# Attention in a fused layer: the product with the values over eight key blocks instead of four, sixteen blocks of exponentials, and two weight loads issued later

## The chip, the core and the metric

The kernel runs on one core of a Trainium2 chip. The metric is device time in microseconds (us) of one execution. Engines: PE (matmuls, with PEld for its weight loads), DVE (vector), ACT (scalar), POOL (GpSimd) and SP, which issues the transfers. Each engine works through its own list of instructions in order; they meet at semaphores (`wait_ge` on one side, `then_inc` on the other).

## The reference

One layer of three parts, each with a layer norm before it and a residual after it, on 128 tokens of width 512:

```python
x = x + xattn(layernorm(x), ctx, ctx, Wq, Wk, Wv, Wo)      # 2048 keys, 32 query heads, 8 kv heads, head size 16
x = x + mamba2(layernorm(x), in_proj, conv, dt, D, norm, out_proj)  # 8 groups of 1024 channels
x = x + experts(layernorm(x), W_gate, W_e, b_e)            # 8 experts, top 2
# xattn, per head: softmax(q @ k.T / 4) @ v
```

## The kernel before, in words

**Attention** comes first and takes the 8 kv heads one after another. For one kv head the 4 query heads that share it are laid side by side: 4 x 128 = 512 columns. The 2048 keys are 16 blocks of 128. A query or key is split into three bf16 parts, and the six pairs of parts that matter are stacked along the contraction (96 rows, tile `kq`, three slots), so one bf16 matmul gives scores of nearly fp32 precision. For each head PE does four kinds of work:

- `rows` (L994): scores with the queries on the partitions, 8 times two matmuls of 512 columns. DVE takes the maximum of each pair (L685), 8 per head, and from them the row maxima (L688 to L695). They are worked out one head ahead.
- `maxima_to_rows` (L1004): four small matmuls that turn the maxima of the next head into two rows; ACT copies them (`take_maxima`, L482) under the stacked queries, so that the score matmul subtracts the maximum itself.
- `columns` (L1017): scores with the keys on the partitions, one matmul of 512 columns for each of the 16 blocks. ACT makes the exponential of each into a block of `pb` (L500). There are three PSUM banks for these; so column b waits until exponential b - 3 is done (L1014), the small matmuls of L1004 counting as one turn of the ring. ACT's copy of the maxima stands in ACT's list ahead of the exponential of block 15.
- `product` (L1028): values times exponentials in fp32, 32 columns wide, so that four key blocks run side by side in the four column strips of the array, into PSUM bank 6. The profile shows each fp32 matmul as two records. The four strips are added later (`combine`, L1097). ACT saves the bank when a head's product is complete (`save_pv`, L488); the save stands in ACT's list ahead of the exponential of block 2 of the next head.

The order on PE is written out by hand in `quarter`: a head is four quarters of four key blocks. In quarter `grp` PE does columns 4grp and 4grp + 1, a `rows` pair of the next head, a product, column 4grp + 2, another `rows` pair, column 4grp + 3. Before the change each quarter has a product of four blocks: grp 1 that of blocks 0 to 3, grp 2 that of 4 to 7, grp 3, after L1004, that of 8 to 11, and grp 0 of the next head that of 12 to 15. `pb` has eight blocks, so ACT waits at L499 for the product two groups back before it writes over a block. In the last head there are no `rows`; the parts of the output projection stand between the quarters.

**Transfers.** SP issues all of them. While head i runs, SP waits for the scores of an earlier head and then issues 12 small transfers (L288) that stack the keys and queries of a later head into its slot. Behind the stacks of heads 3 to 7 it issues one expert's weights each (`load_expert`, 1024 KB, L325); behind those of heads 3 and 4 also larger weights of the scan (L333, L335).

**The scan** (mamba2) follows: 8 groups, each with 64 fp32 matmuls by `wx` and 64 by `wg` (L1158), the output projection with `wo` (L1186), and smaller ones. Each of the three weights has one buffer of 2048 KB, which SP reloads when PE is done with it (`reload`, L356 to L370). Before the scan's first group SP issues the first `wo` (L354), the load of expert 0 and then, once PE is done with `wx` (L358), the `wx` of the second group (L359). The expert layer is last; five experts (3 to 7) are first wanted near the end of the scan (L592).

Of the kernel before, what the change touches and what calls it, by code (L numbers as in the profile page):

```python
# [26 lines left out]
ACT = mybir.ActivationFunctionType  # L27
# [3 lines left out]
DM = 512  # L31
KC = DM // P
# [3 lines left out]
KVH = 8  # L36
REP = 4
NKB = SK // P
KCOLS, QCOLS = SK, REP * P
SLOTS = 3  # L40
# [7 lines left out]
SCALE = float(HD) ** -0.5  # L48
# [4 lines left out]
def score_bank(s, b):  # L53

    return SBANKS[(b + 2 * s) % 3]
# [24 lines left out]
def build(nc, d):  # L80
    ctx = ExitStack()
    with ctx:
# [87 lines left out]
        def carve(arena, sizes):  # L170
            at, out = 0, []
            for n in sizes:
                out.append(arena[:, at:at + n])
                at += n
            assert at <= arena.shape[1], (at, arena.shape)
            return out

        woa_s, pvs_s, pb_s, _, ctx_s = carve(A, [KC * DM, KVH * 512, 8 * 512, 2048, 4 * KC * 512])  # L180
        ctxT = ctx_s.rearrange("p (t k n) -> p t k n", t=4, k=KC)
        woa = woa_s.rearrange("p (k n) -> p k n", k=KC)
        pvs = pvs_s.rearrange("p (h n) -> p h n", h=KVH)
        pb = pb_s.rearrange("p (b n) -> p b n", b=8)
        resid = pb_s[:, 0:KCOLS + QCOLS]

        (wq_s, wk_s, wv_s, sp_s, kq_s, vw_s) = carve(
# [77 lines left out]
        def _(sp):  # L265
# [58 lines left out]
            def load_expert(e, done):  # L324
                sp.dma_start(we[:, e], d["we"][e]).then_inc(done, 16)  # L325

            sp.wait_ge(v_psum, 4)
            for i in range(SLOTS, KVH):
                sp.wait_ge(scores, NKB * (i - 2))
                stack_q(i, ld_kq[i % SLOTS])  # L330
                stack_k(i, ld_kq[i % SLOTS])
                if i == SLOTS:
                    sp.dma_start(wc_v, d["wbc"][1]).then_inc(ld_wo, 16)  # L333
                if i == SLOTS + 1:
                    sp.dma_start(wx[:], d["wx"][0]).then_inc(ld_wx, 16)  # L335
                load_expert(i, ld_we)
            sp.wait_ge(proj_psum, 2)
            sp.dma_start(wg[:], d["wg"][0]).then_inc(ld_wg, 16)

# [16 lines left out]
            def reload(g, first=False, last=False):  # L356
# [8 lines left out]
                if not last:  # L365
# [3 lines left out]
                    sp.dma_start(wg[:], d["wg"][bass.ds(g + 1, 1)].rearrange("o p b k f -> (o p) b k f")  # L369
                                 ).then_inc(ld_wg, 16)  # L370

            load_expert(0, ld_we0)
            reload(0, first=True)
            with sp.Fori(1, NG - 1) as g:
# [11 lines left out]
        @block.gpsimd  # L386
        def _(pool):
            fills = [(be_raw[0:BROWS, :], 0.0), (neghalf, -0.5), (ones1, 1.0), (vw[:, :, :, HD:32], 1.0)]
            fills += [(kq[KROWS:KROWS + MROWS, s, 0:KCOLS], 1.0) for s in range(SLOTS)]
            def rstd_of(n):  # L390

                pool.wait_ge(ln_step, n * 4 + 3)
                pool.tensor_tensor(rstd, vareps, neghalf, ALU.pow).then_inc(rstd_ready, 1)

            for n, (what, value) in enumerate(fills):
                if n:
                    pool.wait_ge(const_set, n)
                if n == 2:
                    rstd_of(0)
                pool.memset(what, value).then_inc(const_set, 1)  # L400

            def v_slot(i, s):
                pool.tensor_copy(vw[:, s, :, 0:HD], vall[:, :, i, :]).then_inc(vslot_ready, 1)  # L403

            pool.wait_ge(v_copied, 4)
            for i in range(SLOTS):
                v_slot(i, i)
            for i in range(SLOTS, KVH):
                pool.wait_ge(pv_groups, 4 * (i - SLOTS) + 4)
                v_slot(i, i % SLOTS)  # L410
            rstd_of(1)

            def conv_params(n):

                pool.tensor_copy(cpar[:], par[:, bass.ds(n, 1), :].rearrange("p o (b c) -> p (o b) c", c=NPAR)
                                 ).then_inc(cpar_set, 1)

            pool.wait_ge(ld_par, 48)
            def skip_term(g, first=False):

                pool.wait_ge(silu_done, g * 2 + 6)
                if not first:
                    pool.wait_ge(yg_ready, g * 2)
                dcol = par[:, bass.ds(g + 2, 1), :].rearrange("p o (b c) -> p (o b) c", c=NPAR)[:, :, 5:6]
                pool.tensor_tensor(xd, xs, dcol.to_broadcast([P, GB, P]), ALU.mult).then_inc(xd_ready, 1)  # L425

            def weights_low(g, q):

                pool.wait_ge(woh_ready, g * 4 + (q + 1))
                pool.tensor_tensor(wo_l[:, 2 * q:2 * q + 2], wo_v[:, 2 * q:2 * q + 2],  # L430
                                   wo_h[:, 2 * q:2 * q + 2], ALU.subtract).then_inc(wol_ready, 1)

            def group_rstd(g):
                pool.wait_ge(gvar_ready, g + 1)
                pool.tensor_tensor(grstd, gvar, neghalf, ALU.pow).then_inc(grstd_ready, 1)

            def group(g, first=False):
                if not first:
                    weights_low(g - 1, 1)
                    pool.wait_ge(ywl_ready, g * 2)  # L440
                    weights_low(g - 1, 2)
                    weights_low(g - 1, 3)
                skip_term(g, first)
                if not first:
                    pool.wait_ge(conv_step, g * 24 + 72)
                conv_params(g + 3)
                if not first:
                    group_rstd(g - 1)
                weights_low(g, 0)

            group(0, first=True)
            group(1)
            with pool.Fori(2, NG - 1) as g:
                group(g)
            group(NG - 1)
            weights_low(NG - 1, 1)
            group_rstd(NG - 1)
            rstd_of(2)
# [3 lines left out]
        def _(act):  # L462
# [20 lines left out]
                               ps[KROWS:KROWS + MROWS, score_bank((s + 2) % SLOTS, NKB), :],  # L483
                               ACT.Copy).then_inc(m_copied, 1)

            def save_pv(i):
                act.wait_ge(pv_groups, i * 4 + 4)
                act.activation(pvs[:, bass.ds(i, 1)].rearrange("p o n -> p (o n)"), ps[:, 6, :],  # L488
                               ACT.Copy).then_inc(pv_saved, 1)

            def attend(i, s, first=False, last=False):
                for b in range(NKB):
                    if b == 2 and not first:
                        save_pv(i - 1)
                    if b == NKB - 1 and not last:
                        take_maxima(i + 1, (s + 1) % SLOTS)
                    act.wait_ge(scores, i * NKB + b + 1)
                    if not first or b >= 8:
                        act.wait_ge(pv_groups, i * 4 + b // 4 - 1)  # L499
                    act.activation(pb[:, b % 8], ps[:, score_bank(s, b), :], ACT.Exp, scale=SCALE).then_inc(probs, 1)  # L500

            take_maxima(0, 0)
            attend(0, 0, first=True)
# [1 line left out]
                for u in range(3):  # L505
                    attend(t * 3 + (1 + u), (1 + u) % SLOTS)
            attend(KVH - 1, (KVH - 1) % SLOTS, last=True)
            save_pv(KVH - 1)


            act.wait_ge(dt_step, 2)
# [419 lines left out]
        def _(pe):  # L931
# [85 lines left out]
                pe.matmul(ps[:, score_bank(s, b), :], kq[0:KROWS + MROWS, s, P * b:P * b + P],  # L1017
                          kq[0:KROWS + MROWS, s, KCOLS:], start=True, stop=True).then_inc(scores, 1)

            def product(i, s, grp):  # L1020

                pe.wait_ge(probs, i * NKB + 4 * grp + 4)
                if grp == 0:
                    pe.wait_ge(vslot_ready, i + 1)


                for j in range(4):
                    last = pe.matmul(ps[32 * j:32 * j + 32, 6, :], vw[:, s, 4 * grp + j], pb[:, (4 * grp + j) % 8],  # L1028
                                     start=grp == 0, stop=grp == 3, tile_position=(0, 32 * j))
                last.then_inc(pv_groups, 1)  # L1030

            def quarter(i, s, grp, turns=None, ahead=True, maxima=True):


                n, c = (i + 1, 2 * grp + 2) if grp < 3 else (i + 2, 0)
                slot = (s + (1 if grp < 3 else 2)) % SLOTS
                first = isinstance(i, int) and i == 0
                columns(i, s, 4 * grp, first)
                columns(i, s, 4 * grp + 1, first)
                if ahead:  # L1040
                    if grp == 3:
                        pe.wait_ge(ld_kq[slot], turns)
                    rows(n, slot, c)
                if grp in (1, 2):
                    product(i, s, grp - 1)
                elif grp == 0 and not first:
                    product(i - 1, (s + 2) % SLOTS, 3)
                columns(i, s, 4 * grp + 2, first)
                if ahead and grp < 3:
                    rows(n, slot, c + 1)  # L1050
                columns(i, s, 4 * grp + 3, first)
                if grp == 3 and maxima:
                    pe.wait_ge(probs, i * NKB + 14)
                    maxima_to_rows(i + 1, s)
                if grp == 3:
                    product(i, s, 2)
                if ahead and grp == 3:
                    rows(n, slot, c + 1)

# [70 lines left out]
            by_token(0)  # L1130
            quarter(i, s, 2, ahead=False)
            by_feature(0)
            quarter(i, s, 3, ahead=False, maxima=False)
            product(i, s, 3)
            pe.wait_ge(ld_woa, 16)
            project_attention(0)
            combine(1, (3,))
# [244 lines left out]
```

## Time and profile before

| | us |
|---|---|
| median of 3 runs | 410.48 |
| range of these runs | 409.35 to 411.05 |
| the profiled execution | 409.43 |
| its span | 407.6 |
| PE busy | 389.6 |
| DVE busy | 284.8 |
| ACT busy | 279.7 |
| POOL busy | 105.5 |

The profile is of one execution; times in its views count from the start of its span. The set-up and the first projections last until about 45 us, the heads of attention until about 153, the scan until about 350, the expert layer until the end. A busy share is a mean over stages, so the stretches are looked at one by one. PE's records overlap, since matmuls are pipelined; the spacing of their starts is the better measure. In the tile names `arena_a` holds `pb`, `pvs` and the context, `arena_b` holds `kq`, the values and more; `ps` is PSUM.

### The profile page before, as it was taken

To read this page: it belongs to the slowest core of one execution; us is meant where nothing else is said; L and a number is where in the kernel's file an instruction comes from. 1 tells how busy PE (TensorE), PEld (TensorE's weight loads), DVE (VectorE), ACT (ScalarE), POOL (GpSimd) and SP (SyncE) were. 2 spreads that over 40 slices of the span, in tenths; PEclk is the share of its full clock that TensorE was granted. 3 is DMA by queue.
4 is the path that set the end of the run, shared out by engine and by line. 5 is a ranking of instruction groups with operands and counts; after the bars stand their busy time and mean duration, and the time that the engine had idled before them with its cause. 6 is when DMAs were issued, how large, how long until landed. Compare 5 with 4: busy or idle time off the path is not lost.

```text
span 407.6 us, 7876 instructions
## 1 busy us (share of the span) xinstructions
PE 389.6 (96%) x2694; PEld 276.7 (68%) x2705; DVE 284.8 (70%) x585; ACT 279.7 (69%) x490; POOL 105.5 (26%) x76
## 2 busy tenths in 40 slices
PE   7999998999999979999999999999999999997996
PEld 2668422222232227998999898999989899964775
DVE  1658686888876125996875769587575948977992
ACT  1231586778778713678977888797887879989422
POOL 1600100000000000003734645373564537351000
PEclk9999999999999999999999999999999999999999
DMA  8813499884330000686596776769677674550000
GB/s 289 336 31 60 91 362 302 276 283 97 122 122 2 0 2 0 217 322 240 206 367 219 257 292 246 264 219 359 224 252 295 244 264 185 191 220 0 2 0 26
DMA packets 12156, 76.30 MB, mean 187 GB/s; under 512 B 3832, under 2 KB 5240, under 8 KB 7144
## 3 DMA queue, kind: packets, MB, share of 16 engines
q1 hardware_dynamic: 12136, 76.04, 52.7%
q8 instruction: 12, 0.20, 0.2%
q14 instruction: 8, 0.07, 0.1%
HBM read 71.74 MB, written 0.36 MB: 177 GB/s over the span
## 4 chain that ended last, share of the span: by engine, by line
PE 78%; ACT 7%; DVE 5%; DMA 5%; issue 2%; SPq 2%; ACTq 0%; POOL 0%
PE ps L1158 28%; PE ps L1186 9%; PE ps L1028 6%; PE ps L1286 6%; PE ps L994 5%; PE ps L1017 4%; PE ps L982 4%; PE ps L1251 3%; PE ps L949 3%; DMA arena_a<-in_ctx 2%; DMA wo<-in_wout 2%; SPq L288 2%; DVE small L685 2%; PE ps L1200 2%; ACT arena_a L500 1%
## 5 line engine op out<-in xcount | busy, mean ns | idle before, releaser
L685 DVE TENSOR_REDUCE small<-ps 128x1 f32<-128x1024 f32 x64 | 76.6, 1222 | 19.0 <-PE ps L994 17.2
L430 POOL TENSOR_TENSOR wo_low<-wo,wo_high 128x1024 fp32r<-128x1024 f32 x30 | 70.9, 2385 | 36.9 <-ACT wo_high L545 21.4
L500 ACT ACTIVATE arena_a<-ps 128x512 f32<-128x512 f32 x128 | 68.6, 601 | 17.2 <-PE ps L1017 16.3
L1158 PE MATMUL ps<-xT,wg 128*128 128x128 f32 x576 | 67.1, 275 | 0.0
L1158 PEld LDWEIGHTS ps<-xT,wg 128*128 128x128 f32 x576 | 65.7, 192 | 0.0
L1158 PE MATMUL ps<-xT,wx 128*128 128x128 f32 x512 | 59.2, 276 | 0.0
L1158 PEld LDWEIGHTS ps<-xT,wx 128*128 128x128 f32 x512 | 57.8, 192 | 1.2 <-issue 1.2
L761 DVE SCALAR_TENSOR_TENSOR arena_b<-ps,cpar,arena_b 128x127 f32<-128x127 f32 (+2 forms) x168 | 44.3, 339 | 2.9 <-ACT arena_b L521 2.6
L1017 PE MATMUL ps<-arena_b 98*128 98x512 bf16 x128 | 41.1, 382 | 2.6 <-ACT arena_b L482 0.7
L545 ACT ACTIVATE wo_high<-wo 128x1024 fp32r<-128x1024 f32 x32 | 31.9, 1044 | 14.3 <-DMA wo<-in_wout 14.3
L1017 PEld LDWEIGHTS ps<-arena_b 98*128 98x128 bf16 x128 | 11.9, 96 | 43.8 <-ACT arena_a L500 30.0
L994 PE MATMUL ps<-arena_b 96*128 96x512 bf16 x128 | 38.1, 380 | 1.6 <-DMA arena_b<-arena_b 1.6
L1028 PE MATMUL ps<-arena_a,arena_b 128*32 128x512 f32 x256 | 35.2, 604 | 0.1
L425 POOL TENSOR_TENSOR arena_b<-arena_b,par 128x1024 f32<-128x1024 f32 x8 | 15.3, 1915 | 50.5 <-ACT arena_b L526 50.5
L403 POOL COPY arena_b<-bc 128x256 f32<-128x256 f32 x8 | 3.1, 402 | 89.6 <-PE ps L1028 62.3
L869 DVE TENSOR_TENSOR arena_b<-arena_b 128x512 f32<-128x512 f32 x32 | 20.0, 685 | 8.9 <-ACT arena_b L571 8.9
L815 DVE SCALAR_TENSOR_TENSOR yw_low<-arena_b,cpar,yw_high 128x128 fp32r<-128x128 f32 x64 | 18.4, 347 | 9.6 <-ACT yw_high L553 9.6
L798 DVE TENSOR_TENSOR arena_b<-ps,arena_b 128x512 f32<-128x512 f32 x16 | 11.0, 687 | 17.9 <-ACT ps L601 16.9
L521 ACT ACTIVATE arena_b<-ps,cpar 128x128 f32<-128x128 f32 x56 | 20.9, 456 | 0.0
L761 DVE SCALAR_TENSOR_TENSOR arena_b<-ps,par,arena_b 128x127 f32<-128x127 f32 (+2 forms) x72 | 19.0, 340 | 2.0 <-ACT arena_b L521 1.9
L994 PEld LDWEIGHTS ps<-arena_b 96*128 96x128 bf16 x128 | 11.5, 98 | 12.9 <-issue 4.2
L553 ACT ACTIVATE yw_high<-arena_b,cpar 128x128 fp32r<-128x128 f32 x64 | 19.5, 387 | 0.0
(156 smaller groups left out, 595.3 us busy)
## 6 DMA issues: line engine op xcount, KB each, us to landing
wx<-in_wx SPq DMA_DIRECT2D x8, 2048.0 KB, 7.7
wg<-in_wg SPq DMA_DIRECT2D x8, 2048.0 KB, 7.7
wo<-in_wout SPq DMA_DIRECT2D x8, 2048.0 KB, 7.7
we<-in_we SPq DMA_DIRECT2D x8, 1024.0 KB, 10.4
arena_a<-in_ctx SPq DMA_DIRECT2D x3, 1024.0 KB, 11.9
arena_b<-arena_b SPq DMA_DIRECT2D x42, 64.0 KB, 2.4
wg<-in_wbc SPq DMA_DIRECT2D x1, 2048.0 KB, 12.9
wo<-in_wbc SPq DMA_DIRECT2D x1, 2048.0 KB, 9.5
```

What stands on the lines that cost most here:

```text
L430: pool.tensor_tensor(wo_l[:, 2 * q:2 * q + 2], wo_v[:, 2 * q:2 * q + 2], wo_h[:, 2 * q:2 * q + 2], ALU.subtract).then_inc(wol_ready, 1)
L500: act.activation(pb[:, b % 8], ps[:, score_bank(s, b), :], ACT.Exp, scale=SCALE).then_inc(probs, 1)
L521: act.activation(xs[:, HB * h + b], ps[:, banks + h, P * b:P * b + P], ACT.Identity, scale=cp[:, HB * h + b, 3:4], bias=cp[:, HB * h + b, ...
L545: act.activation(wo_h[:, 2 * q:2 * q + 2], wo_v[:, 2 * q:2 * q + 2], ACT.Copy).then_inc(woh_ready, 1)
L685: dve.tensor_reduce(mx[:, c:c + 1], ps[:, 2 * (c % 2):2 * (c % 2) + 2, :], AX.XY, ALU.max).then_inc(row_maxed, 1)
L761: dve.scalar_tensor_tensor(xs[:, b, late:], ps[:, banks + h, P * j:P * j + P - late], cp[:, b, k:k + 1], xs[:, b, late:], ALU.mult, ALU.ad ...
L994: last = pe.matmul(ps[:, 2 * (c % 2) + j, :], kq[0:KROWS, s, KCOLS + P * r:KCOLS + P * r + P], kq[0:KROWS, s, at:at + 512], start=True, st ...
L1017: pe.matmul(ps[:, score_bank(s, b), :], kq[0:KROWS + MROWS, s, P * b:P * b + P], kq[0:KROWS + MROWS, s, KCOLS:], start=True, stop=True).th ...
L1028: last = pe.matmul(ps[32 * j:32 * j + 32, 6, :], vw[:, s, 4 * grp + j], pb[:, (4 * grp + j) % 8], start=grp == 0, stop=grp == 3, tile_posi ...
L1158: last = pe.matmul(ps[:, banks + b // HB, P * (b % HB):P * (b % HB) + P], w[:, b, k], xT[:, k], start=k == 0, stop=k == KC - 1)
L1186: last = pe.matmul(ps[:, 6, :], (yw_l if n == 1 else yw_h)[:, b], (wo_l if n == 2 else wo_h)[:, b], start=n == 0 and b == 0, stop=n == 2 a ...
L1286: last = pe.matmul(ps[:, bank, cols], (x_l if n == 1 else x_h)[:, k], w, start=False, stop=n == 2 and k == KC - 1)
```

## The change

One head's product is issued twice, over eight key blocks each, instead of four times over four. The product of blocks 0 to 7 stands in quarter 2, where that of blocks 4 to 7 stood; the product of blocks 8 to 15 stands in quarter 0 of the next head, where that of blocks 12 to 15 stood. In the last head the second half stays two products of four. `pb` becomes a ring of sixteen blocks. Its last part lies where the first quarter of the context was and where experts 3 and 4 were loaded, so these two loads are no longer issued behind the stacks of heads 3 and 4 but after the first `wo` load, ahead of that of expert 0.

```diff
-        woa_s, pvs_s, pb_s, _, ctx_s = carve(A, [KC * DM, KVH * 512, 8 * 512, 2048, 4 * KC * 512])
+        woa_s, pvs_s, pb_s, ctx_s = carve(A, [KC * DM, KVH * 512, 12 * 512, 4 * KC * 512])
+        pb_s = A[:, KC * DM + KVH * 512:KC * DM + KVH * 512 + NKB * 512]
...
-        pb = pb_s.rearrange("p (b n) -> p b n", b=8)
+        pb = pb_s.rearrange("p (b n) -> p b n", b=NKB)
...
-                load_expert(i, ld_we)
+                if i > SLOTS + 1:
+                    load_expert(i, ld_we)
...
+            for e in (SLOTS, SLOTS + 1):
+                load_expert(e, ld_we)
             load_expert(0, ld_we0)
             reload(0, first=True)
...
-                pool.wait_ge(pv_groups, 4 * (i - SLOTS) + 4)
+                pool.wait_ge(pv_groups, 2 * (i - SLOTS) + 2)
...
-            def save_pv(i):
-                act.wait_ge(pv_groups, i * 4 + 4)
+            def save_pv(i, last=False):
+                act.wait_ge(pv_groups, i * 2 + (3 if last else 2))
...
-                    if not first or b >= 8:
-                        act.wait_ge(pv_groups, i * 4 + b // 4 - 1)
-                    act.activation(pb[:, b % 8], ps[:, score_bank(s, b), :], ACT.Exp, scale=SCALE).then_inc(probs, 1)
+                    if not first:
+                        act.wait_ge(pv_groups, i * 2 + b // 8 - 1)
+                    act.activation(pb[:, b], ps[:, score_bank(s, b), :], ACT.Exp, scale=SCALE).then_inc(probs, 1)
...
-            def product(i, s, grp):
-
-                pe.wait_ge(probs, i * NKB + 4 * grp + 4)
-                if grp == 0:
+            def product(i, s, lo, hi):
+
+                pe.wait_ge(probs, i * NKB + hi)
+                if lo == 0:
                     pe.wait_ge(vslot_ready, i + 1)
...
-                for j in range(4):
-                    last = pe.matmul(ps[32 * j:32 * j + 32, 6, :], vw[:, s, 4 * grp + j], pb[:, (4 * grp + j) % 8],
-                                     start=grp == 0, stop=grp == 3, tile_position=(0, 32 * j))
+                for b in range(lo, hi):
+                    j = b % 4
+                    last = pe.matmul(ps[32 * j:32 * j + 32, 6, :], vw[:, s, b], pb[:, b],
+                                     start=b < 4, stop=b >= NKB - 4, tile_position=(0, 32 * j))
                 last.then_inc(pv_groups, 1)
...
-                if grp in (1, 2):
-                    product(i, s, grp - 1)
+                if grp == 2:
+                    product(i, s, 0, 8)
                 elif grp == 0 and not first:
-                    product(i - 1, (s + 2) % SLOTS, 3)
+                    product(i - 1, (s + 2) % SLOTS, 8, NKB)
...
-                if grp == 3:
-                    product(i, s, 2)
+                if grp == 3 and last:
+                    product(i, s, 8, 12)
...
-            quarter(i, s, 3, ahead=False, maxima=False)
-            product(i, s, 3)
+            quarter(i, s, 3, ahead=False, maxima=False, last=True)
+            product(i, s, 12, NKB)
```

## Rows read from the trace of the kernel before

**Rows 1.** Busy time by stretch: us, PE, PEld, DVE, ACT, POOL (xcount), PEclk, DMA share, GB/s

```profile
45.00:68.00 23.00, 20.57 (x113) 6.20 (x114) 19.06 (x22) 17.47 (x33) 0.75 (x3) 1.00 0.87 269
...
93.10:105.40 12.30, 11.93 (x68) 3.51 (x68) 10.11 (x11) 9.64 (x19) 0.40 (x1) 1.00 0.49 129
...
194.00:218.00 24.00, 23.95 (x201) 22.18 (x201) 16.76 (x46) 19.63 (x36) 11.86 (x8) 1.00 0.70 254
```

**Rows 2.** Chain of waits, 80 to 106: start, us, what; shares first

```profile
by line: PE ps L1028 32.2%; PE ps L994 20.9%; PE ps L1017 16.3%; DVE small L685 14.3%; issue 5.7%; ACT arena_a L500 4.6%; PE ps L1004 3.8%; DVE small L693 2.1%; DVE small L695 2.0%; DVE small L688 2.0%; ACTq L488 0.5%; ACT arena_a L488 0.4%
...
93.17 0.22 PE ps L1004
...
95.38 0.43 PE ps L994 x2
...
103.09 0.45 PE ps L994 x2
...
105.48 0.22 PE ps L1004
```

**Rows 3.** Groups by line: busy, mean ns, idle before; then L1028's weight loads

```profile
L500 ACT ACTIVATE arena_a<-ps 128x512 f32<-128x512 f32 x128 | 68.6, 601 | 17.2 <-PE ps L1017 16.3
...
L1028 PEld LDWEIGHTS ps<-arena_a,arena_b x256: 106/109/110, 48.3 to 143.4; 128*32 128x32 f32 x128
```

**Rows 4.** Timeline of one head: start, us, engine, line, xcount, [idle before <-releaser]

```profile
93.59 0.59 ACT L482 ACTIVATE arena_b<-ps 2x512 bf16<-2x512 f32 x1
94.20 0.60 ACT L500 ACTIVATE arena_a<-ps 128x512 f32<-128x512 f32 x1
...
94.78 0.60 PE L1017 MATMUL ps<-arena_b 98*128 98x512 bf16 x2
...
95.74 0.16 PEld L1028 LDWEIGHTS ps<-arena_a,arena_b 128*32 128x32 f32 x8 [0.42 <-issue]
...
96.73 0.10 PEld L1017 LDWEIGHTS ps<-arena_b 98*128 98x128 bf16 x1 [0.84 <-issue]
...
96.98 0.60 ACT L488 ACTIVATE arena_a<-ps 128x512 f32 x1 [0.61 <-PE ps L1028]
...
97.47 2.06 ACT L500 ACTIVATE arena_a<-ps 128x512 f32<-128x512 f32 x4
...
98.11 0.10 PEld L1017 LDWEIGHTS ps<-arena_b 98*128 98x128 bf16 x1 [0.61 <-ACT arena_a L500]
...
99.87 0.39 PE L1017 MATMUL ps<-arena_b 98*128 98x512 bf16 x1
...
100.30 2.23 ACT L500 ACTIVATE arena_a<-ps 128x512 f32<-128x512 f32 x4 [0.76 <-PE ps L1017]
...
100.53 0.81 PE L1017 MATMUL ps<-arena_b 98*128 98x512 bf16 x3
...
101.70 1.06 PE L1028 MATMUL ps<-arena_a,arena_b 128*32 128x512 f32 x8
```

**Rows 5.** Chain of waits, whole span: 16 fp32 records in a row

```profile
18.73 6.87 PE ps L949 x16
```

**Rows 6.** Timeline at the end of head 1

```profile
67.55 0.60 PE L994 MATMUL ps<-arena_b 96*128 96x512 bf16 x2 [1.60 <-DMA arena_b<-arena_b]
```

**Rows 7.** Chain of waits, whole span: columns of the last head

```profile
134.78 0.54 PE ps L1017 x2
...
136.31 0.54 PE ps L1017 x2
```

**Rows 8.** Timeline of SP's issues: the second wx load

```profile
179.89 0.33 SPq L359 DMA_DIRECT2D wx<-in_wx  x1
```

**Rows 9.** Transfers, 174 to 194: GB/s in 40 slices; issues, KB, us to landing

```profile
GB/s 19 27 495 33 197 328 492 426 328 459 426 492 459 229 459 393 426 475 524 360 426 410 492 492 393 393 393 396 109 35 33 1 1 0 0 262 229 98 197 328
...
wx<-in_wx SPq DMA_DIRECT2D x1, 2048.0 KB, 10.5
```

**Rows 10.** Chain of waits, whole span: the second scan group's wx

```profile
193.76 7.34 PE ps L1158 x64
```

More of the change, by code:

```diff
@@ L507, in _ @@
             attend(KVH - 1, (KVH - 1) % SLOTS, last=True)
-            save_pv(KVH - 1)
+            save_pv(KVH - 1, last=True)
             act.wait_ge(dt_step, 2)
@@ L1018, in columns, with quarter @@
                           kq[0:KROWS + MROWS, s, KCOLS:], start=True, stop=True).then_inc(scores, 1)
-            def product(i, s, grp):
-                pe.wait_ge(probs, i * NKB + 4 * grp + 4)
-                if grp == 0:
+            def product(i, s, lo, hi):
+                pe.wait_ge(probs, i * NKB + hi)
+                if lo == 0:
                     pe.wait_ge(vslot_ready, i + 1)
-                for j in range(4):
-                    last = pe.matmul(ps[32 * j:32 * j + 32, 6, :], vw[:, s, 4 * grp + j], pb[:, (4 * grp + j) % 8],
-                                     start=grp == 0, stop=grp == 3, tile_position=(0, 32 * j))
+                for b in range(lo, hi):
+                    j = b % 4
+                    last = pe.matmul(ps[32 * j:32 * j + 32, 6, :], vw[:, s, b], pb[:, b],
+                                     start=b < 4, stop=b >= NKB - 4, tile_position=(0, 32 * j))
                 last.then_inc(pv_groups, 1)
-            def quarter(i, s, grp, turns=None, ahead=True, maxima=True):
+            def quarter(i, s, grp, turns=None, ahead=True, maxima=True, last=False):
                 n, c = (i + 1, 2 * grp + 2) if grp < 3 else (i + 2, 0)
```

## The prediction

> **What bounds the kernel now.** I read the stretches first. In one head's stretch PE is busy 11.93 of 12.30 us, DVE 10.11, ACT 9.64; in a scan group PE is busy 23.95 of 24.00; the granted clock is 1.00 throughout [rows 1]. So PE is nearest to its bound in both, but in attention ACT and DVE are close behind, and PE's busy time hides small waits. Then the chain of waits over two heads: it comes back to the same point, L1004, every 12.32 us (93.17 to 105.48), and by its shares it is no pure PE chain: L1028, the product, has 32%, but the maxima on DVE (L685) 14% and the exponentials on ACT 5% [rows 2]. The reader should see a ring: L1004, ACT's copy of the maxima, score columns, product, save, exponentials, columns, product, rows, DVE, L1004.
>
> Last the groups by line: ACT's exponential idles 17.2 us in all, and score columns (L1017) end 16.3 of it [rows 3]. Almost none ends on a product, so the ring of eight blocks costs nothing today, and a ring of sixteen gains nothing by itself.
>
> **Four products become two.** Times in this part are us after the L1004 start at 93.17, read from the timeline of one head [rows 4] unless said; "column b" is the score matmul of key block b, "exp b" its exponential.
>
> Units. Two bf16 matmuls of 512 columns take 0.43, so 0.22 each [rows 2]. A product of four blocks goes from its weight load at 95.74 to the next column at 96.73: 1.00, and it starts 0.31 after the last row matmul, 0.09 more than the 0.22 of a stream. Exponentials in a row come every (2.06 - 0.60)/3 = 0.48; from an exponential's start to a column that waited for it is 98.11 - 97.47 = 0.65; from a column to its exponential 100.30 - 99.87 = 0.43.
>
> A product of eight is not in the trace. Each four blocks are two passes of four matmuls. Lower end: passes follow each other as 512-column fp32 records with new weights do elsewhere, 6.87/16 = 0.43 [rows 5]: 1.00 + 2 x 0.43 = 1.86. Upper end: nothing is saved, 2.00. I take 1.86, since that row also loads new weights per record. The rest of PE's work is unchanged in count.
>
> (A rule speaks against 1.86. The Trainium skill, TensorE: Matmul & The Clock Gate, Part 3, "The mechanism", says that a weight load overlaps running matmuls only where the row group differs. The product's matmuls all use 128 rows, and a load is 0.106 to 0.110 [rows 3]. With one exposed load for each of the two added passes a product of eight would be about 2.07; at 12 of them on the path, 2.5 us more than my sum. The 0.43 of [rows 5], also 128 rows, shows no such gap; were the rule to hold, the third rival below would be the case.)
>
> Now the walk through one head.
> - The product after L1004 (blocks 8 to 11, 1.00) goes. PE could be 1.0 earlier, but column 1 needs exp 15, and exp 15 is behind ACT's copy of the maxima, which itself needs L1004: copy at 0.42, exp 15 at 1.03 (94.20), so column 1 at 1.68 against 1.83 before (94.78 plus 0.22). Only 0.15 is won; the removed product had been filling this wait.
> - The product at the head's start now takes blocks 8 to 15: it starts at 2.42 and ends at 4.28, where column 2 was at 3.56: 0.71 later. Queued behind it on PE are columns 2 to 5; on ACT the save (96.98) waits for its end, and exp 2 waits behind the save: 4.30 + 0.71 = 5.01, column 5 at 5.66.
> - The product of blocks 0 to 3 goes (1.09 with its lead). PE could reach column 6 at 5.66 + 0.65 = 6.31, but ACT now works without pause: exp 2 at 5.01, exp 6 four places later at 6.93, and column 9 needs exp 6: 7.58, against 7.79 before (100.53 plus two columns). Of 0.38 that would be left of the gain (1.09 - 0.71), 0.21 is kept.
> - The product at grp 2 (before at 8.53, now 8.32) takes blocks 0 to 7, to 10.18: 0.65 later than before. Behind it are column 10 and the last two row matmuls, and for these DVE waits, whose last maximum is on the chain to the next L1004 (rows at 103.09, L1004 at 105.48) [rows 2].
>
> So one head takes about 0.65 more: 12.97. With a product of 2.00 it would be 0.93, with 1.72 (four passes of 0.43, no lead or tail) 0.37.
>
> How many heads? Heads 2 to 6 run at this pitch: 5 x 0.65 = 3.25. In head 1 PE waits 1.60 at 67.55 for a transfer of stacked keys [rows 6]; what heads 0 and 1 lose (at most 2 x 0.65) fits in that. The transfer is issued upon head 0's last scores, so it could move with that head, 0 to 0.65; the DMA engines are 0.87 busy there [rows 1], so I take 0: the queue and not the issue sets it.
>
> The last head has no row matmuls and no DVE. Its first product adds 0.86. The product of blocks 0 to 3 goes, but column 7 needs exp 4, which is column 4 plus 0.43, and then 0.65: 1.08 after column 4, where the chain has 136.31 + 0.22 - 134.78 = 1.75 [rows 7]. That is 0.86 + 1.08 - 1.75 = 0.19 later. The product of blocks 0 to 7 adds 0.86. Its third group of four is split as before. Together 1.05.
>
> Attention: 3.25 + 1.05 = 4.3 us more.
>
> **The other edits.** ACT's, POOL's and SP's new thresholds on the product count: no wait of theirs gets longer than the walk has, 0. The weights of the values and the copy into their slots are read three heads apart, so POOL's copy has a head's time of cover, 0; without it, its 0.40 would stand before a product.
>
> **Two expert loads moved.** They leave SP's queue behind the stacks of heads 3 and 4. That gains nothing: the one transfer PE waits for [rows 6] is issued ahead of both. They now stand ahead of expert 0 and of the second wx load, which SP issues at 179.89 [rows 8], and all go through one hardware queue. The wx load lands 10.5 after its issue, at 190.4, and while it waits and runs the queue moves 197 to 524 GB/s, 411 in the mean of its 24 busy slices [rows 9]. Two more MB (2.10 million bytes) ahead of it take 5.1 us: landing at 195.5. PE wants it at 193.76 [rows 10], a margin of 3.4 today, so PE waits 1.7 us. Ends: 0, if the queue has room that I don't see; 3.0 at the 328 of its slower slices. I take 1.7, by the mean. PE is full after that [rows 1], so the wait stays. The small cs loads and the second wg load are queued behind it; both are wanted only behind its 64 matmuls of 7.34 us [rows 10]. Expert loads 3 and 4 themselves are used only after the scan.
>
> **Sum.** 4.3 + 1.7 = 6.0. The profiled execution took 409.43 (span 407.6 and 1.8 around it), so 415.4 on its own measure. The runs shown have the median 410.48, 1.05 above it, which would give 416.5; I take 416.0 between the two.
>
> **Rivals.**
> - *Fewer turns win.* PE is the bound throughout and each merged pair saves its lead and tail: 2.00 + 2 x 0.09 against 1.86 + 0.09, 0.23; in seven heads twice and in the last once, 15 x 0.23 = 3.5 us. For it: PE's 97% in [rows 1], the 32% of L1028. It decides from the point where column 1 and column 9 follow the row matmuls without waiting for ACT. Against it: exp 15 and exp 6 come too late by the times above. With the loads hidden: 405.9, faster. With the 1.7 wait of wx: 407.6, within 0.5%. Chances 0.07 and 0.08.
> - *The moved loads are hidden* and only attention grows: 409.43 + 4.3 = 413.7, or 414.3 on the middle measure. For it: the margin of 3.4 on wx. Against: the transfers stand in line there already. 0.20.
> - *A product of eight saves nothing* (2.00 or longer): 12 of them on the path at 0.14 add 1.7: 417.7. For it: the lead and tail of each group might be the weight loads and not the switch of kind. 0.10.
> - *My case*, 414.8 to 417.2: 0.55.
>
> **How the numbers follow.** Slower by over 0.5% (0.5% being about what a measurement of this kernel can tell from no change): 0.55 + 0.20 + 0.10 = 0.85; the same 0.08; faster 0.07. The range, 412.3 to 418.8, takes in both bounds of the product (5 x 0.28 and 2 x 0.14 above) and the wx wait from 0 to 3.0, and leaves out the two cases of the first rival and a little of the tails.
>
> **What would show it.** Right: L1004 every 13.0; a product piece of 1.86; ACT's save waiting 0.86 longer for L1028 in each head; column 9 (L1017) ended by ACT; PE's first L1158 on wx in the second scan group waiting for a transfer, some 1.7. Wrong: a pitch at or under 12.3, which would mean that ACT is not what column 1 and column 9 wait for; no DMA wait at the second wx load; a product of eight at 2.0 or 1.72. If head 1's transfer wait does not shrink, heads 0 and 1 cost too.

## The result, and the profile after

The changed kernel takes 417.27 us in the median of 4 runs (416.30 to 420.19), the kernel before on the same chip 410.42: the ratio is 1.0182, 95% interval 1.0125 to 1.0238. It is slower, by 6.9 us in the medians. The profiled execution took 416.30 (span 414.5) against 409.43 (407.6). The forecast was 416.0, in a range from 412.3 to 418.8. Two of the four executions had a mean granted clock under 1.00 (417.88 us at 0.995, 420.19 at 0.99), as some executions of every kernel here have, and took longer, so the steps below are read from the pitches and waits of one execution each and not from single times.

The two spans can be laid beside each other, cut at points that both have: the start of the small matmuls of the maxima (L1004 before, L1008 after; the later lines moved by 4 or 5), the residual after attention, and the first `wx` matmul of the second scan group.

| stretch, us | before | after | more |
|---|---|---|---|
| first PE instruction to the first L1004 | 43.17 | 43.98 | 0.81 |
| heads 0 and 1 | 24.16 | 23.90 | -0.26 |
| heads 2 to 6 | 61.66 | 65.21 | 3.55 |
| last head, to the residual | 22.32 | 23.38 | 1.06 |
| residual to `wx` of the second scan group | 41.20 | 42.91 | 1.71 |
| the rest | 213.95 | 213.94 | -0.01 |

Here is one head in the chain of waits of the changed kernel (start, us, what); it answers to [rows 2].

```profile
95.14 0.40 PE ps L1008 x4
...
96.18 0.61 ACT arena_a L504
96.83 0.39 PE ps L1021
97.22 0.43 PE ps L998 x2
97.65 1.90 PE ps L1033 x16
...
102.08 0.65 ACT arena_a L504
102.78 0.39 PE ps L1021
103.17 0.43 PE ps L998 x2
103.60 1.85 PE ps L1033 x16
105.45 0.32 PE ps L1021
105.78 0.45 PE ps L998 x2
106.25 1.23 DVE small L689
...
108.17 0.40 PE ps L1008 x4
```

The ring closes every 13.03 us instead of 12.32. Both products of eight (x16 records) are on it, and twice an ACT exponential (L504) stands in it right ahead of a score column (L1021): exponential 15 ahead of column 1 at 96.83, and exponential 6 ahead of column 9 at 102.78. Neither stood on the ring before; there the one exponential on it was exponential 2 ahead of column 5, as the chain before has it:

```profile
97.47 0.60 ACT arena_a L500
...
98.12 0.39 PE ps L1017
```

The timeline of the same head answers to [rows 4] (in brackets: idle time before, and who ended it).

```profile
95.46 0.60 PE L998 MATMUL ps<-arena_b 96*128 96x512 bf16 x2
95.56 0.59 ACT L486 ACTIVATE arena_b<-ps 2x512 bf16<-2x512 f32 x1
...
96.82 0.10 PEld L1021 LDWEIGHTS ps<-arena_b 98*128 98x128 bf16 x1 [0.45 <-ACT arena_a L504]
...
97.58 1.92 PE L1033 MATMUL ps<-arena_a,arena_b 128*32 128x512 f32 x16
...
99.43 0.10 PEld L1021 LDWEIGHTS ps<-arena_b 98*128 98x128 bf16 x1 [0.84 <-issue]
...
99.68 0.60 ACT L492 ACTIVATE arena_a<-ps 128x512 f32 x1 [1.80 <-PE ps L1033]
...
100.17 4.02 ACT L504 ACTIVATE arena_a<-ps 128x512 f32<-128x512 f32 x8
...
105.81 2.72 ACT L504 ACTIVATE arena_a<-ps 128x512 f32<-128x512 f32 x5 [1.62 <-PE ps L1021]
```

Three things to see. The row matmuls that follow the small matmuls now start at 95.46, 0.85 us earlier after L1008 than before, but column 1 starts 1.69 after L1008, where it was 1.84: of the 0.85 only 0.15 was kept, the rest went into waits for ACT. A product of eight takes 99.43 - 97.58 = 1.85 to the next column. And ACT runs eight exponentials without a pause (4.02) and then waits 1.62 for the column that stands behind the second product: it works in bursts between the products, and on the ring PE waits for it ahead of columns 1 and 9.

Then the transfers: the chain of waits around the second scan group, and PE's own wait there.

```profile
185.04 15.48 DMA wx<-in_wx
...
200.56 7.41 PE ps L1163 x64
```

```profile
PE ps L1163 <- DMA wx<-in_wx: 1.6, 1, 1.6
```

The second `wx` load takes 15.48 from issue to landing where it took 10.5 [rows 9], and PE waits 1.6 for it.

### The profile page after: what moved, and what is told of

It reads as the page before. It is cut to its first block, busy times and chain, and to the rows that moved or that the text cites. A ratio compares the mean times of both kernels' runs of the same rounds, so it can differ in the third digit from the quotient of the medians.

```text
span 414.5 us, 7879 instructions
## 1 busy us (share of the span) xinstructions
PE 392.1 (95%) x2705; PEld 278.7 (67%) x2705; DVE 284.1 (69%) x585; ACT 278.3 (67%) x490; POOL 105.4 (25%) x76
## 4 chain that ended last, share of the span: by engine, by line
PE 73%; ACT 9%; DMA 8%; issue 5%; DVE 4%; ACTq 0%; SPq 0%; POOL 0%; DVEq 0%
PE ps L1163 28%; PE ps L1191 9%; PE ps L1033 7%; PE ps L1291 6%; ACT arena_a L504 4%; DMA wx<-in_wx 4%; PE ps L998 3%; PE ps L986 3%; PE ps L1256 3%; PE ps L1021 3%; PE ps L953 3%; DMA arena_a<-in_ctx 2%; DVE small L689 2%; DMA wo<-in_wout 2%; PE ps L1205 1%
## 5 line engine op out<-in xcount | busy, mean ns | idle before, releaser
L504 ACT ACTIVATE arena_a<-ps 128x512 f32<-128x512 f32 x128 | 67.0, 614 | 15.1 <-PE ps L1021 14.4
L1021 PE MATMUL ps<-arena_b 98*128 98x512 bf16 x128 | 43.2, 383 | 6.3 <-ACT arena_b L486 2.7
L1021 PEld LDWEIGHTS ps<-arena_b 98*128 98x128 bf16 x128 | 12.0, 96 | 45.4 <-ACT arena_a L504 26.4
L1033 PE MATMUL ps<-arena_a,arena_b 128*32 128x512 f32 x256 | 31.0, 599 | 0.1
L530 ACT ACTIVATE arena_b<-arena_b 128x512 f32<-128x512 f32 x16 | 10.2, 647 | 12.3 <-DVE arena_b L765 12.3
```

What stands on the lines that cost most here:

```text
L504: act.activation(pb[:, b], ps[:, score_bank(s, b), :], ACT.Exp, scale=SCALE).then_inc(probs, 1)
L1033: last = pe.matmul(ps[32 * j:32 * j + 32, 6, :], vw[:, s, b], pb[:, b], start=b < 4, stop=b >= NKB - 4, tile_position=(0, 32 * j))
```

## The experiments

All ratios are to runs of the kernel before on the same chip (410.2 and 410.3 us in the median on the two chips used). "Pitch" is the distance of the small matmuls of the maxima from one head to the next in heads 2 to 6. "Loads late" means the first edit below, which experiments 2 to 4 and the products of eight in experiment 5 have too; where the number of products of a head changes, the thresholds on their count change with it.

**1. The loads alone, from both sides.** First the changed kernel with the two loads issued later, then the kernel before with the loads as changed.

```diff
+            load_expert(0, ld_we0)
+            reload(0, first=True)
             for e in (SLOTS, SLOTS + 1):
                 load_expert(e, ld_we)
-            load_expert(0, ld_we0)
-            reload(0, first=True)
```

> The changed kernel, with the loads of experts 3 and 4 issued only after the reloads that follow the first scan group (behind the second wx and wg load) instead of ahead of expert 0 and wx. Theory: the second wx load again lands about 10.5 us after its issue, PE's wait of 1.6 us at the second scan group is gone, attention keeps its pitch of 13.03 us per head: about 1.6 us less than the changed kernel, span near 412.9. Rival (the wait comes from lost DMA rate and not from the place in the queue, or it only moves to the third group's wx): no change, span 414.5.

```diff
-                load_expert(i, ld_we)
+                if i > SLOTS + 1:
+                    load_expert(i, ld_we)
...
+            for e in (SLOTS, SLOTS + 1):
+                load_expert(e, ld_we)
             load_expert(0, ld_we0)
```

> The kernel before, with only the two expert loads moved as in the change; products of four and the ring of eight stay. Theory: attention keeps its pitch of 12.32 us per head, and PE waits 1.6 to 1.7 us for wx at the second scan group: 1.6 us more than before (409.3 on the span, about 412 on the run). Rival (attention grows because of the changed transfers, not the products): pitch near 13.0, about 5 us more.

Measured: with the loads late the ratio is 1.0130 (1.0081 to 1.0178), with the loads alone 1.0048 (1.0011 to 1.0085), 2.0 us of 410.2. The issue of the second `wx` load in the first kernel (KB, us to landing) and two turns of its ring; then PE's wait in the second kernel and two turns of its ring:

```profile
wx<-in_wx SPq DMA_DIRECT2D x1, 2048.0 KB, 10.6
```

```profile
95.07 0.40 PE ps L1008 x4
...
108.10 0.40 PE ps L1008 x4
```

```profile
PE ps L1161 <- DMA wx<-in_wx: 1.8, 1, 1.8
```

```profile
109.55 0.22 PE ps L1007
...
121.87 0.22 PE ps L1007
```

With the loads late, `wx` lands after 10.6 as in the kernel before, PE does not wait, residual to `wx` is 41.20 again, and the pitch stays 13.03. With the loads alone PE waits 1.8, and the pitch is 12.32 in heads 3 to 6. So the wait is the place in the queue, and attention's part is not the transfers. The two parts add up: 1.0130 and 1.0048 against 1.0182. By the times alone the first kernel couldn't be told from the changed one, since their intervals overlap; the wait that is gone shows it.

Both executions also have stretches that don't belong to the change. In the second kernel head 1 waited 2.7 us for its stacked keys, and in the stretch after it the mean granted clock was 0.89 (the columns are those of [rows 1]), so that head 2 took 13.97. In the first, the last head took 26.67 against 23.38: the mean clock was 0.67 from 135 to 140, where its first product took 3.16 instead of 1.85, and 0.72 from 155 to 160, where PE does short pieces of the output projection with waits between. Whether the waits brought the clock down isn't shown.

```profile
PE ps L997 <- DMA arena_b<-arena_b: 2.7, 1, 2.7
```

```profile
70.00:85.00 15.00, 14.61 (x77) 4.05 (x81) 10.20 (x11) 10.00 (x19) 0.40 (x1) 0.89 0.68 225
```

```profile
155.00:160.00 5.00, 3.67 (x10) 1.65 (x9) 1.11 (x3) 0.00 (x0) 0.00 (x0) 0.72 0.00 0
```

**2. The ring of sixteen alone.** Loads late, products of four in their old places (`product(i, s, 4 * grp - 4, 4 * grp)` in quarters 1 and 2, 8 to 12 behind the small matmuls, 12 to 16 at the next head's start).

> Loads late as in e1, the ring of sixteen blocks, but products of four in the places of the kernel before: the ring alone. Theory (ACT did not wait for the ring): pitch 12.32 us per head as before, no wait for wx, so the time of the kernel before. Rival (the ring of eight held ACT back): pitch under 12.2, some 1 us faster or more.

Measured: 1.0000 (0.9961 to 1.0040). The chain of waits has the small matmuls at the old pitch:

```profile
91.22 0.22 PE ps L1008
...
103.54 0.22 PE ps L1008
```

12.32 again: a deeper ring that nobody waited for is worth nothing, as the groups by line had it [rows 3], and it costs nothing either.

**3. One merge at a time.** Second half first, then the first half.

```diff
-                if grp == 2:
-                    product(i, s, 0, 8)
+                if grp in (1, 2):
+                    product(i, s, 4 * grp - 4, 4 * grp)
                 elif grp == 0 and not first:
                     product(i - 1, (s + 2) % SLOTS, 8, NKB)
```

> Loads late as in e1; of the two merges only the second half is made: blocks 8 to 15 in one product at the head's start, nothing after the small matmuls of the maxima; blocks 0 to 3 and 4 to 7 stay two products in quarters 1 and 2. Theory (the place decides): the product that went had filled a wait for ACT, so only 0.15 is won, and 0.86 is added on the ring: pitch 12.32 + 0.71 = 13.03, as much as both merges together. Rival (size decides, each merge costs half): pitch 12.67. Rival (a merge saves PE time): 12.1.

```diff
                 if grp == 2:
                     product(i, s, 0, 8)
                 elif grp == 0 and not first:
-                    product(i - 1, (s + 2) % SLOTS, 8, NKB)
+                    product(i - 1, (s + 2) % SLOTS, 12, NKB)
...
-                if grp == 3 and last:
+                if grp == 3:
                     product(i, s, 8, 12)
```

> Loads late as in e1; of the two merges only the first half is made: blocks 0 to 7 in one product in quarter 2, none in quarter 1; blocks 8 to 11 after the small matmuls of the maxima and 12 to 15 at the next head's start stay. Theory: columns 6 to 9 come forward by 0.9, held back by ACT, then DVE's maxima hold the row matmuls of quarter 2 so that the product starts about 0.7 earlier and takes 0.86 more: pitch 12.32 + 0.17 = 12.49. Rival (size decides, each merge costs half): 12.67. Rival (a merge saves PE time): 12.1.

Measured: 1.0132 (1.0087 to 1.0177) for the second half alone, 0.9979 (0.9950 to 1.0007) for the first half alone. The chains of waits, second half first:

```profile
82.87 0.40 PE ps L1008 x4
...
84.55 0.39 PE ps L1021
...
85.38 1.90 PE ps L1033 x16
...
95.91 0.40 PE ps L1008 x4
```

```profile
91.77 0.22 PE ps L1008
...
97.99 0.65 ACT arena_a L504
98.69 0.39 PE ps L1021
99.08 0.43 PE ps L998 x2
99.51 1.85 PE ps L1033 x16
...
104.08 0.22 PE ps L1008
```

The second half alone costs the whole 0.7 (pitch 13.04), the first half nothing (12.31). So it isn't "a merge costs a third of a microsecond": the one that cost took away the product behind L1004, which had stood in front of a wait. The first-half expectation missed by 0.18. It let DVE's maxima follow each other at their full length of 1.22 to 1.23; in a run they start every 1.14 (6.95 and 8.08 after L1008 in this kernel), so DVE did not hold the row matmuls of quarter 2. What stands ahead of the product in the chain is exponential 6 (97.99), and the product started at 7.67, which is 0.86 earlier than before and not the 0.7 of the expectation: just what it is longer by.

**4. The save's place.** Loads late, and ACT's save ahead of exponential 5: `if b == 5 and not first`.

> The changed kernel with loads late as in e1 and ACT's save of the finished product ahead of exponential 5 instead of 2, so that exponentials 2 to 4 no longer stand behind it. Theory (from column 5 to column 9 ACT's exponentials in a row are the chain, so the save only changes its place in it, and column 9 then waits for an exponential behind the save): pitch 13.03 or up to 0.35 more, no gain. Rival (the save's place at the product's end is what costs): pitch 0.3 to 0.5 less.

Measured: one execution, 416.96, so the pitch alone is read. The chain of waits:

```profile
81.25 0.40 PE ps L1008 x4
...
94.64 0.40 PE ps L1008 x4
```

The pitch is 13.38, 0.35 more: exponential 2 starts 0.30 sooner (4.73 after L1008 for 5.03), but the save is then one more piece in ACT's unbroken row between it and column 9.

**5. The places of the products.** If places decide, products of four and of eight should both gain from better ones. First the kernel before with a new order in `quarter` (n1 is i + 1, s1 and s2 are the slots of the next two heads; the last head keeps the old order), and ACT's save ahead of exponential 3; then products of eight in an order of their own, with ACT's save ahead of exponential 4.

```diff
+                if grp == 0:
+                    rows(n1, s1, 2)
+                    for b in (0, 1, 2):
+                        columns(i, s, b, first)
+                    rows(n1, s1, 3)
+                    if not first:
+                        product(i - 1, s2, 3)
+                    columns(i, s, 3, first)
+                elif grp == 1:
+                    columns(i, s, 4, first)
+                    rows(n1, s1, 4)
+                    columns(i, s, 5, first)
+                    rows(n1, s1, 5)
+                    columns(i, s, 6, first)
+                    product(i, s, 0)
+                    columns(i, s, 7, first)
+                elif grp == 2:
+                    columns(i, s, 8, first)
+                    rows(n1, s1, 6)
+                    columns(i, s, 9, first)
+                    columns(i, s, 10, first)
+                    rows(n1, s1, 7)
+                    columns(i, s, 11, first)
+                    product(i, s, 1)
+                else:
+                    for b in (12, 13, 14):
+                        columns(i, s, b, first)
+                    if ahead:
+                        pe.wait_ge(ld_kq[s2], turns)
+                        rows(i + 2, s2, 0)
+                    columns(i, s, 15, first)
+                    if ahead:
+                        rows(i + 2, s2, 1)
+                    pe.wait_ge(probs, i * NKB + 14)
+                    maxima_to_rows(i + 1, s)
+                    product(i, s, 2)
```

> The kernel before (ring of eight, products of four, loads as before) with another order on PE in heads 0 to 6: the row matmuls one place earlier (the first pair ahead of column 0), each product one to two places later, so that ACT has two or three score banks in hand and DVE two pairs of rows while PE works on a product; ACT's save ahead of exponential 3 instead of 2. The first product of a head starts behind column 2 and a row pair; that of blocks 8 to 11 stays behind the small matmuls of the maxima. Theory (the waits around the products set the pitch, not PE's work): by the same step times the pitch falls from 12.32 to about 11.5, 0.8 less in each of heads 2 to 6, about 4 us in all. Rival (transfers of the stacked keys, which start at a head's last scores, are then too late): pitch held near 12. Rival (PE's work sets the pitch): no change.

```diff
...
+                    rows(n1, s1, 3)
+                    columns(i, s, 3, first)
+                    if not first:
+                        product(i - 1, s2, 8, NKB)
+                elif grp == 1:
+                    rows(n1, s1, 4)
+                    columns(i, s, 4, first)
...
+                    columns(i, s, 12, first)
+                    product(i, s, 0, 8)
+                    columns(i, s, 13, first)
+                    if ahead:
+                        pe.wait_ge(ld_kq[s2], turns)
+                        rows(i + 2, s2, 0)
+                    columns(i, s, 14, first)
+                    columns(i, s, 15, first)
+                    pe.wait_ge(probs, i * NKB + 14)
+                    maxima_to_rows(i + 1, s)
+                    if ahead:
+                        rows(i + 2, s2, 1)
```

> The changed kernel with loads late as in e1, products of eight and ring of sixteen, but with another order on PE in heads 0 to 6: row matmuls one place earlier, the product of blocks 8 to 15 behind column 3 instead of column 1, that of blocks 0 to 7 behind column 12 instead of column 9; ACT's save ahead of exponential 4. Theory (the place of a product decides, not its size): pitch from 13.03 to about 12.0, so 5 us less than e1 in heads 2 to 6, and under the kernel before. Rival (a product of eight is too long for three score banks wherever it stands): pitch 12.7 or more.

Measured: 0.9886 (0.9847 to 0.9925) for the new order with products of four, 406.19 us in the median: faster than both kernels. With products of eight 1.0024 (0.9984 to 1.0063): as fast as the kernel before. Chains of waits, fours first, with their shares over 80 to 108:

```profile
by line: PE ps L1028 34.7%; PE ps L1017 31.8%; PE ps L994 31.3%; PE ps L1004 2.8%
...
91.77 0.15 PE ps L1004
91.91 0.06 PE ps L1028
...
102.92 0.43 PE ps L994 x2
103.36 0.15 PE ps L1004
```

```profile
by line: PE ps L998 30.4%; PE ps L1033 30.0%; PE ps L1021 28.8%; ACT arena_a L504 4.6%; issue 3.6%; PE ps L1008 3.4%; ACTq L501 0.2%; ACTq L503 0.2%
...
79.97 0.32 PE ps L1008 x4
...
86.11 0.60 ACT arena_a L504
86.75 0.39 PE ps L1021
...
92.14 0.31 PE ps L1008 x4
```

The pitch is 11.59 with fours and 12.17 with eights. In the first chain there is nothing left but PE: no exponential, no maximum. That is what a PE-bound attention looks like; the 97% busy PE of [rows 1] was not one. The stacked keys, which start at a head's last scores, were not late: in heads 2 to 6 no transfer stands in the chain. With eights one wait for ACT (86.11) is left in the chain, behind the long product, and the pitch is 0.17 above the 12.0 of the expectation.

So the place counts for much: the same two products of eight cost 0.86 a head less in the new order than in the old one. But the size isn't ruled out. In the old order eights were 0.71 a head behind fours (13.03 against 12.32), in the new ones they are 0.58 behind (12.17 against 11.59). The two new orders differ from each other, and in each of them rows, products and ACT's save move together, so these runs show what an order does as a whole. Whether eights have a place in which PE waits for nobody was not found.

## Why the prediction was right

Step by step, against the trace after:

- *A product of eight, 1.86.* Measured 1.85 (97.58 to 99.43): the record spacing of [rows 5] carried over. So the sentence of the Trainium skill (TensorE: Matmul & The Clock Gate, Part 3, "The mechanism") did not set the time here: by the estimate from it a product would take 2.07, and the two added passes show no exposed load. The passes of one product start at 97.58, 98.04, 98.46 and 98.89, and the loads at 98.04 and 98.47 leave no gap between them.
- *Column 1 waits for exponential 15, 0.15 won of 1.0.* Measured 1.69 after L1008 against 1.84: 0.15.
- *The product at the head's start ends 0.71 later, save and exponential 2 with it.* The product starts at 2.44, column 2 at 4.30, exponential 2 at 5.03; forecast 2.42, 4.28, 5.01. The sign that ACT's save would wait 0.86 longer was off: it waits 1.80 where it waited 0.61, 1.19 longer. Exponential 1 starts 0.47 earlier (2.14 after L1008 for 2.61), since column 0 is free to come earlier too, and the walk gave it only the 0.15 of column 1. This idle time is ahead of the save and costs nothing.
- *Column 9 waits for exponential 6.* Forecast 7.58, measured 7.64; it is on the chain, 0.70 behind the start of exponential 6 (102.08 to 102.78), where 0.65 was reckoned.
- *Pitch 12.97.* Measured 13.03, so 3.55 in five heads instead of 3.25. The 0.06 by which it is short is column 9's, carried to the next product (8.39 for 8.32).
- *Heads 0 and 1, 0.* The step was off, to the good side: -0.26. As the walk had it, the heads did lose time, and a shorter wait for the stacked keys covered it. Head 0 took 10.87 for 10.58, and head 1 has the full pitch of 13.03, where it takes 12.33 in the kernel of experiment 2, whose stacked keys came without a wait: 0.99 together. Head 1 waited 0.3 for its transfer instead of 1.6, which gave back 1.3. But this wait is anything from none to 2.7 in the executions here, so that it was long enough in the one that the forecast started from was luck; against an execution without it, heads 0 and 1 cost 1.0.
- *Last head, 1.05.* Measured 1.06.
- *The second `wx`, 1.7.* Measured 1.6 as PE's wait and 1.71 in the stretch; the landing 200.52 was 10.5 + 5.0 after its issue, where 5.1 was forecast for two more loads in line.
- *What the sum left out.* 0.81 went before the first L1004, where the instructions are the same. The first load of the context took 9.20 in the chain of waits instead of 8.38, and that is all of it; the stretch took 42.4 to 44.6 us in the profiled executions of all kernels here, and less than before in experiment 2, which has the same layout. So it is the first loads, and not the change. With it the forecast on its own measure, 415.4, becomes 416.2, beside 416.30 measured. That they are so close is in part luck, as 0.30 too little in heads 2 to 6 and 0.26 too much in heads 0 and 1 cancel.

The median, 417.27, is 1.3 above the forecast and just outside the 414.8 to 417.2 of the prediction's own case. By the time alone the third rival, with 417.7, would fit as well; the 1.85 of the trace decides between them.

Of the rivals, *fewer turns win* fell with the second-half merge, which alone costs what both cost, and with the waits for ACT where it said there would be none. Its saving is there (a pair of fours took 2.00 with a lead of 0.09 each, a product of eight takes 1.85 with one of 0.09), but it would have needed an order in which PE doesn't then wait for ACT, and neither of the two tried with eights is one. *The moved loads are hidden* fell with the 1.6; *a product of eight saves nothing* with 1.85.

The cause of the loss is shown from both sides: with the loads put later the wx wait is gone, and with the loads alone it is there; with only the first half merged the loss in attention is gone, and with only the second half it is whole. That the place does it more than the size is shown in part: another order brings products of eight back to the time of the kernel before, but fours gain nearly as much from theirs (0.73 a head, and eights 0.86).

## What to carry to other kernels

A piece of work that stood in front of a wait was nearly free there (0.15 of 1.0 was won by taking it away); before merging or moving it, look for what the engine does next and who releases that. An engine that is 97% busy on a ring of three engines is not yet the bound: the chain of waits says so, when other engines appear in it. In such a ring the order of the lists can be worth more than the number of turns: here a new order, with ACT's save one place later, gave 0.73 us a head, and fewer turns lost some in either order. And a load that moved ahead of another in the same queue delayed it by its transfer time, here 5.0 us for 2 MB against a margin of 3.4.

## What the runs showed of the hardware

- Maxima of 128 x 1024 on DVE take 1.22 us each, but in a run they start every 1.14 (three took 3.49 in the changed kernel); a step time from a lone one is 0.08 too long for each that follows.
- In two traces here the granted clock went for a stretch from 1.00 to 0.50, the lower of its two levels. With the loads alone it was 0.50 from 72 to 74 us, after PE had waited 2.7 us for a transfer. With the loads late it was 0.50 from 158 to 160, in the tail of attention, after PE had done short pieces between waits; with the other such stretch in that head, the last head took 3.3 us more. In the kernel before PE waited 1.6 us for the same kind of transfer and the clock stayed at 1.00. What decides it wasn't tried.
